# Adding expert rows into the output by accumulating scatters instead of a last pass

**Profiler page.** The page is one execution under the profiler, slowest core; times in us unless marked ns, Lnnn a source line. Parts: engine busy times, 40 slices in busy tenths (PEclk is TensorE's granted clock), DMA queues, the critical chain, the costliest instruction groups (busy, mean ns, idle before and its releaser), DMA issues. The chain is left out here.

```text
span 216.3 us, 4145 instructions
## 1 busy us (share of the span) xinstructions
PE 159.8 (74%) x1223; PEld 144.0 (67%) x1223; DVE 120.4 (56%) x325; ACT 90.0 (42%) x137; POOL 121.0 (56%) x181
## 2 busy tenths in 40 slices
PE   2993684989499988888879788878878959793000
PEld 1382453978499977787879688878778858783000
DVE  2998569688857864444545354545444536461052
ACT  2330787156367553545445435444444443310000
POOL 0181246438803767676767676766667676645040
PEclk9999599699879999999999999999999999999655
DMA  6999800001000111111111101110110111200594
GB/s 189 375 450 390 300 1 3 2 0 39 12 12 12 42 36 35 36 36 36 36 33 36 36 26 36 36 36 31 36 40 28 45 27 35 39 16 0 146 296 140
DMA packets 13928, 17.12 MB, mean 79 GB/s; under 512 B 1759, under 2 KB 12387, under 8 KB 13664
## 3 DMA queue, kind: packets, MB, share of 16 engines
q1 hardware_dynamic: 5472, 8.98, 11.6%
q0 software_dynamic: 2496, 4.66, 7.7%
q10 hardware_dynamic: 5952, 3.38, 5.4%
HBM read 12.82 MB, written 4.65 MB: 81 GB/s over the span
## 5 line engine op out<-in xcount | busy, mean ns | idle before, releaser
L415 ACT COPY GU<-Wgu 128x1024 f32 x39 | 40.8, 1046 | 41.6 <-PE bank L1055 41.5
L515 POOL DMA_INDIRECT expert_rows<-Y,sidx x39 | 39.6, 1015 | 31.6 <-POOL sidx L512 31.6
L507 POOL DMA_INDIRECT XG<-xn_rows,gidx x39 | 39.9, 1022 | 10.8 <-POOL gidx L505 10.5
L1067 PE MATMUL bank<-DN,HG 128*128 128x128 f32 x312 | 41.4, 275 | 1.1 <-DVE Y L842 1.1
L1047 PE MATMUL bank<-XGT,GU 128*128 128x128 f32 x312 | 42.1, 279 | 0.0
L1055 PE MATMUL bank<-XGT,GU 128*128 128x128 f32 x312 | 41.4, 276 | 0.0
L1055 PEld LDWEIGHTS bank<-XGT,GU 128*128 128x128 f32 x312 | 39.9, 198 | 0.0
L1067 PEld LDWEIGHTS bank<-DN,HG 128*128 128x128 f32 x312 | 38.0, 192 | 1.4 <-DVE HG L831 0.7
L1047 PEld LDWEIGHTS bank<-XGT,GU 128*128 128x128 f32 x312 | 38.8, 196 | 0.0
L778 DVE COPY XGT<-bank 128x128 f32<-128x128 f32 x39 | 11.4, 291 | 42.2 <-PE bank L1038 42.0
L442 ACT ACTIVATE SG<-bank 128x512 f32<-128x512 f32 x39 | 23.3, 597 | 27.1 <-PE bank L1047 27.1
(11 more groups left out here) (135 smaller groups left out, 176.7 us busy)
## 6 DMA issues: line engine op xcount, KB each, us to landing
Wgu<-gate_up SPq DMA_DIRECT2D x1, 4096.0 KB, 16.5
Wd<-down SPq DMA_DIRECT2D x1, 2048.0 KB, 21.1
xn_rows<-XN ACTq DMA_DIRECT2D x4, 256.0 KB, 11.7
XN<-expert_rows SPq DMA_DIRECT2D x4, 256.0 KB, 5.6
A<-expert_rows ACTq DMA_DIRECT2D x4, 256.0 KB, 6.1
out<-X SPq DMA_DIRECT2D x3, 256.0 KB, 2.3
XG<-xn_rows,gidx POOLq DMA_INDIRECT x39, 2.5
expert_rows<-Y,sidx POOLq DMA_INDIRECT x39, 2.3
```

What stands on the lines that cost most here:

```text
L415: nc.scalar.copy(GU[:, r].rearrange("p k i -> p (k i)"), Wgu[:, bass.ds(e * (2 * I), 2 * I)]).then_inc(gate_up_placed, 1)
L507: nc.gpsimd.indirect_dma_start(XG[:, r], None, xn_rows, bass.IndirectOffsetOnAxis(gidx[:, r], 0)).then_inc(gathered[r], 16)
L515: nc.gpsimd.indirect_dma_start(expert_rows, bass.IndirectOffsetOnAxis(sidx[:, r], 0), Y[:, r], None, bounds_check=TOP * T - 1, oob_is_err= ...
L1067: last = mm(bank[4][:, 0:D], HG[:, r, c * P:(c + 1) * P], DN[:, r, c * D:(c + 1) * D], start=(c == 0), stop=(c == IC - 1))
```

**Timings so far.**

| what | value |
|---|---|
| measured time, median of 3 runs | 217.51 us (216.09 to 219.17) |
| span of the profiled execution | 216.3 us |
| busy, TensorE matmul | 159.8 us (74%) |
| busy, GpSimd | 121.0 us (56%) |
| busy, VectorE | 120.4 us (56%) |
| busy, ScalarE | 90.0 us (42%) |
| bytes moved by DMA | 17.12 MB |

**Reference program.**

```python
h = silu(xf @ gw.T) * (xf @ uw.T)          # I = 512
eo = h @ dw.T
out = out + mask[:, None] * eo * mean_w    # for each of the 8 experts
...
x = x + attn(xn) + ffn(xn)
```

**Modification.**

`expert_rows` and the last pass are gone. As soon as x + attention is complete, it is stored to the output (four stores), and each tile's scatter then adds its rows to the output in DRAM. A scatter waits until the one before it has landed, since two tiles may hold the same token. Both indirect DMAs read their indices from the index table itself, with no copies, and the scatter has no bounds check. Pads now point to rows that their tile doesn't use and add zeros there; VectorE finds those rows in 15 small steps (`pad_rows`), and TensorE counts with eight small matmuls. GpSimd's loop is written out. The attention adds on VectorE come two to a tile, at tiles 0 and 1, instead of one each at tiles 1 to 4.

```diff
@@ sync engine
+            for q in range(NBATCH):
+                sp.wait_ge(attention_added, q + 1)
+                sp.dma_start(out_d[q], quarter(X, q)).then_inc(out_stored, 16)
             for r in range(RING):
                 sp.wait_ge(scattered[r], 16 * NR)
-            for q in LOAD_ORDER:
-                sp.dma_start(quarter(first_rows, q), er_d[0, q]).then_inc(first_loaded[q], 16)
-            for q in range(NBATCH - 1):
-                sp.wait_ge(final_ready, q + 1)
-                sp.dma_start(out_d[q], quarter(X, q)).then_inc(out_stored, 16)
-            sp.wait_ge(out_stored, 16 * NBATCH)
...
@@ gpsimd
-            def gather(r, tile):
-                nc.gpsimd.tensor_copy(gidx[:, r], IDX[:, tile, 0:1]).then_inc(indices_copied, 1)
-                pool.wait_ge(indices_copied, 1)
+            def gather(s):
+                r = s % RING
+                if s >= RING:
+                    pool.wait_ge(xgt_made, s - RING + 1)
                 nc.gpsimd.indirect_dma_start(
-                    XG[:, r], None, xn_rows, bass.IndirectOffsetOnAxis(gidx[:, r], 0)).then_inc(gathered[r], 16)
-                pool.sem_clear(indices_copied)
-
-            def scatter(r, tile):
-                nc.gpsimd.tensor_copy(sidx[:, r], IDX[:, tile, 1:2]).then_inc(indices_copied, 1)
-                pool.wait_ge(indices_copied, 1)
-
+                    XG[:, r], None, xn_rows, bass.IndirectOffsetOnAxis(IDX[:, s, 0:1], 0)).then_inc(gathered[r], 16)
+
+            def scatter_add(s):
+                r = s % RING
+                pool.wait_ge(y_ready, s + 1)
+                if s == 0:
+                    pool.wait_ge(pad_step, 15)
+                    pool.wait_ge(out_stored, 16 * NBATCH)
+                else:
+                    pool.wait_ge(scattered[(s - 1) % RING], 16 * ((s - 1) // RING + 1))
                 nc.gpsimd.indirect_dma_start(
-                    expert_rows, bass.IndirectOffsetOnAxis(sidx[:, r], 0), Y[:, r], None,
-                    bounds_check=TOP * T - 1, oob_is_err=False).then_inc(scattered[r], 16)
-                pool.sem_clear(indices_copied)
+                    out, bass.IndirectOffsetOnAxis(IDX[:, s, 1:2], 0), Y[:, r], None,
+                    compute_op=ALU.add).then_inc(scattered[r], 16)
...
-            with pool.Fori(0, NR - 2) as i:
-                for r in range(RING):
-                    gather_next(i, r, bass.ds(i * RING + r + AHEAD, 1))
-                    scatter_made(i, r, bass.ds(i * RING + r, 1))
...
+            for s in range(NS):
                 if s + AHEAD < NS:
-                    gather_next(i, r, slice(s + AHEAD, s + AHEAD + 1))
-                scatter_made(i, r, slice(s, s + 1))
-            for r in range(RING):
-                pool.wait_ge(scattered[r], 16 * NR)
...
@@ vector engine
+            def pad_rows(j):
...
+                elif j == 1:
+                    ins = v.tensor_tensor(padded, k_("tiles").unsqueeze(2).to_broadcast([P, NS, E]),
+                                          over_tiles(last_tile[:], NS), ALU.is_equal)
+                elif j == 2:
+                    ins = v.tensor_tensor(padded, padded, over_experts(code[:], NS), ALU.mult)
+                elif j == 3:
+                    ins = v.tensor_reduce(last_code[:], padded.rearrange("p s e -> p e s"), AX_X, ALU.add)
...
+                elif j == 6:
+                    ins = v.tensor_tensor(missing16, k_("lanes").unsqueeze(1).to_broadcast([P, E, P]),
+                                          beyond[:].unsqueeze(2).to_broadcast([P, E, P]), ALU.is_ge)
...
+                else:
+                    ins = v.tensor_tensor(IDX[:, :, 1], row[:], pad_row[:], ALU.add)
+                ins.then_inc(pad_step, 1)
...
-                    if fixed and 1 <= s <= NBATCH:
-                        add_attention(s - 1)
+                    if fixed and 2 * s < NBATCH:
+                        add_attention(2 * s)
+                        add_attention(2 * s + 1)
...
+            for j in range(8, 13):
+                pad_rows(j)
+            for j in range(3, 8):
                 mean_weight(j)
+                if j < 5:
+                    pad_rows(10 + j)
...
-            dve.wait_ge(attention_added, NBATCH)
-            for q in range(NBATCH - 1):
-                dve.wait_ge(first_loaded[q], 16)
-                v.tensor_tensor(quarter(X, q), quarter(X, q), quarter(first_rows, q),
-                                ALU.add).then_inc(first_added, 1)
-                second_added(q)
@@ tensor engine
+                    pe.wait_ge(pad_step, 7)
+                    for e in range(E):
+                        last = mm(bank[4][:, 2 * P + e:2 * P + e + 1], missing16[:, e], ones16[:, 0:1],
+                                  start=True, stop=True)
+                    last.then_inc(missing_counted, 1)
```

More of the change, by code:

```diff
@@ L39 @@
 TAKEN = 1e30
-NO_ROW = 2 * TOP * T
 _SIZES = dict(ident=P, upper=P, ones=P, prefix=P, total=E, rev=E, tiles=NS, lanes=P, steps=NT,
-              below=E * E, code=TOP * NT, heads=D, headsel=H, experts=E, powers=RING)
+              below=E * E, code=TOP * NT, past=1, before=1, heads=D, headsel=H, experts=E, powers=RING)
 COL, _at = {}, 0
@@ L78, in constants @@
     token = P * np.arange(NT)[None, :] + p[:, None] + 1
-    put("code", np.concatenate([-token, token], 1))
+    put("code", np.concatenate([token, token], 1))
+    put("past", P - 1.0 - p[:, None])
+    put("before", p[:, None] - float(P))
     put("heads", (p[:, None] // HD) == (p[None, :] // HD))
@@ L96, in moe_attention_block @@
         xn_rows = nc.dram_tensor("xn_rows", (T, D), F32, kind="Internal").ap()
-        expert_rows = nc.dram_tensor("expert_rows", (TOP * T, D), F32, kind="Internal").ap()
         X = sb("X", [P, NT, D])
@@ L168, in moe_attention_block @@
         code = sb("code_of_slot", [P, NS])
-        row1 = sb("row1", [P, NS])
-        second = sb("second", [P, NS])
-        pad = sb("pad", [P, NS])
+        real = sb("real", [P, NS])
+        fake = sb("fake", [P, NS])
+        row = sb("row", [P, NS])
+        last_tile = sb("last_tile", [P, E])
+        last_rows = sb("last_rows", [P, E])
+        last_code = sb("last_code", [P, E])
+        beyond = sb("beyond", [P, E])
+        missing = sb("missing", [P, E])
+        pad_row = sb("pad_row", [P, NS])
         IDX = sb("IDX", [P, NS, 2], U32)
@@ L180, in moe_attention_block @@
         scale = sb("scale", [P, NS])
-        gidx = sb("gidx", [P, RING, 1], U32)
-        sidx = sb("sidx", [P, RING, 1], U32)
         XG = sb("XG", [P, RING, D])
@@ L190, in moe_attention_block @@
         Y = sb("Y", [P, RING, D])
-        first_rows, second_rows = XN, A
+        missing16 = OHlo[:].rearrange("p a b -> p (a b)")[:, 0:E * P].rearrange("p (e n) -> p e n", n=P)
+        padded = lanes16[:].rearrange("p a b -> p (a b)").bitcast(F32)[:, 0:NS * E].rearrange("p (s e) -> p s e", e=E)
         def k_(name, n=None):
@@ L265, in moe_attention_block @@
         scattered = [sem(f"scattered{r}") for r in range(RING)]
-        indices_copied = sem("indices_copied")
         xgt_made = sem("xgt_made")
@@ L276, in moe_attention_block @@
         y_ready = sem("y_ready")
[L277 to L282, removed]
+        missing_counted = sem("missing_counted")
+        pad_step = sem("pad_step")
         out_stored = sem("out_stored")
@@ L286, in moe_attention_block @@
         xn_d = xn_rows.rearrange("(q c p) d -> q p c d", p=P, c=TPB)
-        er_d = expert_rows.rearrange("(k q c p) d -> k q p c d", k=TOP, p=P, c=TPB)
         out_d = out.rearrange("(q c p) d -> q p c d", p=P, c=TPB)
@@ L500, in _ @@
             pool.wait_ge(xn_stored, 16 * NBATCH)
-            def gather(r, tile):
-                nc.gpsimd.tensor_copy(gidx[:, r], IDX[:, tile, 0:1]).then_inc(indices_copied, 1)
-                pool.wait_ge(indices_copied, 1)
+            def gather(s):
+                r = s % RING
+                if s >= RING:
+                    pool.wait_ge(xgt_made, s - RING + 1)
                 nc.gpsimd.indirect_dma_start(
-                    XG[:, r], None, xn_rows, bass.IndirectOffsetOnAxis(gidx[:, r], 0)).then_inc(gathered[r], 16)
-                pool.sem_clear(indices_copied)
-            def scatter(r, tile):
-                nc.gpsimd.tensor_copy(sidx[:, r], IDX[:, tile, 1:2]).then_inc(indices_copied, 1)
-                pool.wait_ge(indices_copied, 1)
-                nc.gpsimd.indirect_dma_start(
-                    expert_rows, bass.IndirectOffsetOnAxis(sidx[:, r], 0), Y[:, r], None,
-                    bounds_check=TOP * T - 1, oob_is_err=False).then_inc(scattered[r], 16)
-                pool.sem_clear(indices_copied)
[L521 to L527, removed]
-            for r in range(RING):
-                gather(r, slice(r, r + 1))
+                    XG[:, r], None, xn_rows, bass.IndirectOffsetOnAxis(IDX[:, s, 0:1], 0)).then_inc(gathered[r], 16)
[7 more added lines that the diff above has]
```

(81 more changed lines are left out.)

**Predicted.** The prediction took the chain of accumulating scatters to set the loop's pace: 77 + 38 x 3.3 + 3.0 = 205.4 us of span, plus 1.2 us, gives 206.6 us; it predicted 207 us, range 195 to 232 us.

**Effect.** The kernel now needs 12.1% more time.

The kernel after takes 243.32 us (median of 4 runs, 243.06 to 244.97), the kernel before in the same runs 217.91 us. The ratio is 1.121, with a 95% interval of 1.113 to 1.129: slower by 12%. The profiled execution spans 241.5 us against 216.3 us.

What follows compares the result with a forecast made beforehand.

Steps and rivals of the forecast that it cites:

- two sizes of the link: Scatter chain in the expert loop: 3.0 us from issue to landing plus 0.3 us to the next issue, period 3.3 us.
- the second term: Scatter chain in the expert loop: 0.3 us from a scatter's landing to the issue of the next.
- The opposite case: Scatter chain: reading, adding, writing cost 4 us to landing, period 4.3 us, about 245 us; slower by over 2%: chance 0.35.
- break-even step: Expert loop: the period from scatter to scatter at which the change neither gains nor loses, put at 3.6 us.
- the start: Before the expert loop's scatters: attention adds, four output stores and pad steps move the first scatter from 70 to 77 us.
- the end: Behind the last scatter: the last pass, 14.9 us, goes; the span ends with that scatter's landing, 3.0 us after issue.

**Why the prediction was wrong.**

**The main cause.** In the kernel after, the expert loop is bound by a serial chain of accumulating scatters: each waits for the landing of the one before. A scatter lands 3.3 us after its issue and the next is issued 0.75 us after that, which makes one link of the chain: 4.09 us a tile on average, where the kernel before took 3.41 us; over 38 steps that is 26.2 us lost, while the stretch ahead of the first scatter grew by 7.7 us and the one behind the last shrank by 8.7 us. Neither half does this alone. With the additions kept but spread over three arrays, so that no scatter waits for its neighbour, the step from scatter to scatter was 3.18 us and the span 207.0 us (the three arrays were not added up). With the wait kept and the addition left out, so that rows overwrite the output, landing took 2.2 us, the step was 3.05 us and the span 201.2 us. Only together do they exceed the 3.41 us of the loop before.

| span, us (step, us) | plain scatter | accumulating scatter |
|---|---|---|
| not chained | 216.3 (3.41), kernel before, with index copies and last pass | 207.0 (3.18) |
| chained | 201.2 (3.05) | 241.5 (4.09), kernel after |

**What failed: two sizes of the link.** The prediction named this chain and put a link at 3.0 us for the landing plus 0.3 us from landing to the next issue, a step of 3.3 us, just under the old pace. Measured were 3.3 us (a plain scatter 2.2 to 2.3) and 0.75 us. The larger miss is the second term, 0.45 us. The prediction gave no working for its 0.3 us; the kernel before had 0.27 us of idle time in front of gathers, but 0.82 us in front of scatters. With three arrays, where the awaited landing had long come, it was 0.30 us; behind a landing that is waited for, 0.75 us with the addition, and 0.78 us of idle time without it. Why that wait costs more than 0.30 us the runs don't show. The two errors count 38 times: 38 x (4.09 - 3.3) = 30 us of the 36.1 us between the predicted span of 205.4 us and the measured 241.5 us. The opposite case that the prediction named, a link of 4.3 us and about 245 us, was close to what happened, though by another split (4 us of landing and 0.3 us of gap), and its break-even step of 3.6 us lay well under the measured one. With the start and the end as measured, the break-even was lower still, (216.3 - 77.67 - 8.25) / 38 = 3.43 us.

**Where the longer landing comes from.** A good half of it is GpSimd's own writing, which the prediction left at 1.0 us a transfer. Near the end of the loop, where no gather runs beside it, a scatter of the kernel after was written in 1.55 us, its first packet started 2.12 us after its issue, and it landed after 3.17 us; in the chain without addition these were 0.97, 1.54 and 2.23 us. So the packets start 0.57 us behind the writing in both, 0.58 us of the 0.94 us are the longer writing, and 0.36 us come after the first packet. The records of the packets show 16 packets of 4096 bytes for the rows of a plain scatter and 128 packets of 512 bytes for an accumulating one. GpSimd's DMA queue on the pages of before and after (packets, MB, share of 16 engines):

```profile
q0 software_dynamic: 2496, 4.66, 7.7%
...
q0 software_dynamic: 6864, 5.12, 16.3%
```

The Trainium skill, "DMA: Bandwidth & Descriptors", section "Anatomy of one DMA — SWDGE (gpsimd) path", gives about 2.0 us plus bytes / 436e3 us for a transfer that GpSimd issues; for the 64 KB of a tile that makes an estimate of 2.15 us. The plain scatters of these traces agree with 2.2 to 2.3 us; the accumulating ones took 3.3 us.

**What was right: the start.** The prediction, which gave no working for it, moved the first scatter from 70 to 77 us, behind the attention adds, the stores of x + attention to the output and the steps that find unused rows for the pads; it came at 77.67. The last thing it waited for were the stores. This is the timeline of the kernel after there, and the first scatter of the chain without addition:

```profile
70.12 4.76 SPq L342 DMA_DIRECT2D out<-X  x4
...
71.74 0.34 DVE L853 TENSOR_SCALAR Y<-bank,scale 128x128 f32<-128x128 f32 x1
...
72.00 1.28 DVE L860 TENSOR_TENSOR X<-X,A 128x512 f32<-128x512 f32 x2
```

```profile
77.72 1.00 POOL L508 DMA_INDIRECT out<-Y,IDX  x1 [9.45 <-DMA out<-X]
```

The first Y is there at 72.1 us, but the last pair of attention adds ends at 73.3; the last store has landed at 76.80 by the trace's record of its semaphore, and the scatter follows 0.87 us later. (The profile's timeline names a Y as what released that scatter, but it is the Y of a later tile.) When the pads were dropped by a bounds check, so that no unused rows had to be found, the stores and the first scatter came 4 us earlier, the scatter at 73.6 us, so 4.1 of the 7.7 us from 69.96 to 77.67 belong to that work.

**What failed: the end.** The prediction took away the whole 14.9 us of the last pass and let the kernel end with the landing of the last scatter. The last scatter of the kernel after is issued at 233.25 us; with the 3.17 us of those before it, it has landed at about 236.4 us, and the span ends at 241.5. The waits of the sync engine's queue (us in total, times, longest) in the kernels before and after show it standing at the closing of the program:

```profile
SPq L88 <- PEq L88: 1.6, 1, 1.6
...
SPq L89 <- PEq L89: 4.8, 1, 4.8
```

This wait is 5.1 us with plain chained scatters and 5.3 us in the kernel before with only its last pass taken away, so it goes with ending right behind a GpSimd transfer, not with the addition. The stretch from the last scatter to the end thus shrank by 8.7 us only, and the prediction's end was 5.25 us too short. What is done in those 5 us, and whether the last pass had hidden it, the traces don't show; it stays open. (The measured time also stands 1.8 us above the span here, not the 1.2 us that the prediction added.)

**What was not at fault.** GpSimd's own work doesn't bind the loop: with three arrays it ran at 3.18 us a tile, although each accumulating scatter still took 1.6 us to write. The zeros of the pads hardly matter: with 896 of 4992 rows dropped, the step was 4.08 us and the median landing 3.3 us. Scatters that moved no row still took 2.7 us to land, against 3.17 us for the same ones with zeros to add, so most of a link stays whatever the number of rows.

That the chain can't simply be cut stands in the Trainium skill, "DMA: Bandwidth & Descriptors", section "Rules for kernel authors": an accumulating transfer reads its target and writes it later, and what another accumulating transfer writes there in between is lost. The wait itself wasn't taken away here with one target, since that would be a race; no run shows it.

**What to carry to other kernels.**

Before transfers are put into a chain, multiply one link by its count: landing plus the gap to the next issue, against the pace of the loop as it is. Count the writing of the descriptors into the landing, since the packets start only behind it. Here 3.3 + 0.75 us against 3.41 us decided it, and an error of half a microsecond in a link was worth 19 us over 38 steps. A chain hides behind the loop only where its link is shorter than the other work of a turn; spreading the targets over several arrays takes the landing off the path (3.18 us a tile here), at the price of adding them up at the end, which wasn't measured.

**What the runs showed of the hardware that was not expected.**

- An accumulating indirect scatter of 128 rows of 512 bytes takes GpSimd 1.59 us to write and lands 3.3 us after its issue; a plain one 1.0 us and 2.2 to 2.3 us. Its rows go in 128 packets of 512 bytes, those of a plain one in 16 of 4096. In both the first packet starts 0.57 to 0.58 us after the writing.
- An accumulating scatter whose rows were all dropped by its bounds check still landed only after 2.7 us.
- GpSimd issued an accumulating scatter 0.75 us after the landing that it waited for, but only 0.30 us after its own preceding instruction when nothing was waited for.
- Reading the indices in place from a table with a stride cost a gather nothing: it was written in 1.0 us and landed after 2.5 us, as with copied indices.
- A program whose last work is a GpSimd transfer stood 4.8 to 5.3 us at its closing wait in five kernels, against 1.6 us in the kernel before, where other work followed it.
